# Softmax weights of a selected-token attention: turned by TensorE into a group bank instead of by a transfer

### What does this kernel compute?

```python
def reference(x, ...):           # x: 16 x 2048 x 1024, f32
    # layer 1: linear attention of every token (cumulative k v^T state)
    x = x + layernorm(linear_attention(layernorm(x)))
    # layer 2: 512 tokens of a sequence, picked by a router, get attention and a gated MLP
    h = layernorm(x)
    idx = top_k(h @ w_router, 512)
    q, k, v = split(rmsnorm(h[idx], g1) @ W_qkv.T)          # 16 heads of 64
    att = softmax(causal(q @ k.T / 8))                        # 512 x 512 a head
    o = att @ v
    x_attn = o @ W_out.T
    h2 = rmsnorm(h[idx] + x_attn, g2)
    x_ff = (silu(h2 @ W1.T) * (h2 @ W2.T)) @ W3.T
    h[idx] = h[idx] + x_attn + x_ff
    return x + layernorm(h)
```

### What was edited?

The turning transfer of SyncE is taken out. A new kind of group, `("p", u)`, turns the weights of unit `u` on TensorE (2 (qt + 1) matmuls with the identity) into a group bank as bf16, at the head of the groups of step `u + 2`; VectorE copies them to the buffer that the transfer wrote, after the row maximum of step `u + 2`. ScalarE's exponentials wait for the turn of four units before instead of the transfer. The last two units are turned at the head of the tail. The 16 picks at step 3 move ahead of the step's groups.

```diff
 def step_groups(u):
-    r = []
+    r = [("p", u - 2)] if u >= 2 else []
...
 def tail_groups():
+    r = [("p", 62), ("p", 63)]
...
-    if _k[0] in ("op", "t"):
+    if _k[0] in ("op", "t", "p"):          # copied out by VectorE
...
-            def turn_p(u):
...
-                e.dma_start_transpose(
-                    pt[b][u % LAG].ap(0, (128, 2 * (qt + 1)), (1, 128)),
-                    pb[b][u % LAG].c(0, 256 * (qt + 1))).then_inc(s_pT[u % LAG], 16)
...
+            def keep_weights(u):           # VectorE
+                b, qt, pair = unit(u)
+                key = ("p", u)
+                e.wait_ge(s_g, GI[key] + 1)
+                w = 256 * (qt + 1)
+                e.tensor_copy(pt[b][u % LAG].c(0, w),
+                              pj[BANK[GI[key]]].bitcast(BF16)[:, 0:w]).then_inc(s_evv, 1)
...
                 row_max(u)
+                if u >= 2:
+                    keep_weights(u - 2)
...
                 if u >= LAG:                # ScalarE, exps
-                    e.wait_ge(s_pT[u % LAG], 16 * (u // LAG))
+                    e.wait_ge(s_g, GI[("p", u - LAG)] + 1)
...
+                elif kind == "p":           # TensorE, group
+                    b, qt, pair = unit(key[1])
+                    e.wait_ge(s_exp, key[1] + 1)
+                    for k in range(2 * (qt + 1)):
+                        r = e.matmul(dst.bitcast(BF16)[:, k * 128:(k + 1) * 128],
+                                     pb[b][key[1] % LAG].c(k * 128, 128),
+                                     identb.c(0, 128), start=True, stop=True,
+                                     is_transpose=True)
...
-                e.wait_ge(s_pT[u % LAG], 16 * (u // LAG + 1))   # TensorE, weighted
+                wait_evicted(e, ("p", u))
...
-            for u in range(NU - LAG, NU):
+            for u in range(NU - LAG, NU - 2):
                 weighted(u)
             for key in tail_groups():
                 group(key)
+                if key[0] == "p":
+                    weighted(key[1])
```

More of the change, by code:

```diff
@@ L82, in tail_groups @@
 def tail_groups():
-    r = [("op", 1, 2, 0), ("op", 1, 2, 1), ("o", 1, 3), ("u", 0, 16), ("op", 1, 3, 0),
+    r = [("p", 62), ("p", 63)]
+    r += [("op", 1, 2, 0), ("op", 1, 2, 1), ("o", 1, 3), ("u", 0, 16), ("op", 1, 3, 0),
          ("op", 1, 3, 1), ("u", 0, 17), ("u", 0, 18), ("h", 1, 2), ("u", 0, 19),
@@ L363, in build_program @@
             sem("s_fden"), sem("s_fon"))
-        s_pT = [sem(f"s_pT{i}") for i in range(LAG)]
         s_lg, s_rs, s_bs, s_y = sem("s_lg"), sem("s_rs"), sem("s_bs"), sem("s_y")
@@ L471, in sync_program @@
                     store_row(n - 2)
-            def turn_p(u):
[L474 to L480, removed]
-                e.dma_start_transpose(
-                    pt[b][u % LAG].ap(0, (128, 2 * (qt + 1)), (1, 128)),
-                    pb[b][u % LAG].c(0, 256 * (qt + 1))).then_inc(s_pT[u % LAG], 16)
[L485 to L491, removed]
+            for m in (30, 31):
+                store_row(m)
+            e.wait_ge(s_sc, 32)
+            e.dma_start(out=g2bc.c(0, 1024), in_=g2_in[:, :]).then_inc(s_fc, 16)
             for i in range(3):
@@ L1130, in vector_program @@
                         make_h2(1, qt)
+            keep_weights(62)
+            keep_weights(63)
             weigh(22)
@@ L1432, in scalar_program @@
                 for key in step_groups(u):
-                    if key[0] not in ("op", "t"):
+                    if key[0] not in ("op", "t", "p"):
                         evict(key)
@@ L1449, in scalar_program @@
                     rms(1, key[2])
-                if key[0] != "op":
+                if key[0] not in ("op", "p"):
                     evict(key)
@@ L1776, in tensor_program @@
                     rank_sums(30, pj[2], 16, True)
+                if u == 3:
+                    for c in range(16):
+                        pick(1, c, gm, pj[2], 48)
                 for key in step_groups(u):
@@ L1784, in tensor_program @@
                     rank_sums(31, pj[2], 32, False)
-                if u == 3:
-                    for c in range(16):
-                        pick(1, c, gm, pj[2], 48)
                 if u >= LAG:
                     weighted(u - LAG)
-            for u in range(NU - LAG, NU):
+            for u in range(NU - LAG, NU - 2):
                 weighted(u)
```

### Where does the old version spend its time?

One profiled execution on the slowest core, in us unless ns is written; L12 is line 12 of the kernel. 1 busy time (PEld: TensorE's weight loads), 2 busy tenths in 40 slices (PEclk: granted clock), 3 DMA queues, 4 the chain that ended last, 5 costly groups with the idle time before them and its releaser, 6 DMA issues.

```text
span 1309.8 us, 22556 instructions; the slowest of 8 cores (1294.1 to 1309.8 us)
## 1 busy us (share of the span) xinstructions
PE 1036.1 (79%) x6618; PEld 507.0 (39%) x6724; DVE 729.2 (56%) x1640; ACT 576.1 (44%) x1199; POOL 356.5 (27%) x597
## 2 busy tenths in 40 slices
PE   2798779798878788887799876658666869999994
PEld 1343444344434344443344333334233434444441
DVE  3444677677677677675567655574254551044353
ACT  2564454546454546453355232246256444333111
POOL 3000134635353446355346311211010002013000
PEclk9799788889888889887788788769787989999997
DMA  9942446444435364424344950657962235855011
GB/s 232 171 95 59 104 101 117 89 106 102 94 85 109 65 123 96 89 50 89 89 90 93 153 110 17 115 132 136 102 140 49 51 71 96 141 86 151 17 65 48
DMA packets 135208, 128.63 MB, mean 98 GB/s; under 512 B 106118, under 2 KB 106630, under 8 KB 134320
## 3 DMA queue, kind: packets, MB, share of 16 engines
q1 hardware_dynamic: 116688, 76.60, 28.5%
q0 software_dynamic: 17824, 50.33, 20.6%
q10 hardware_dynamic: 576, 0.24, 0.1%
HBM read 114.56 MB, written 20.97 MB: 103 GB/s over the span
## 4 chain that ended last, share of the span: by engine, by line
PE 61%; DVE 14%; issue 9%; DMA 6%; ACT 5%; POOL 2%; SPq 1%; DVEq 1%; ACTq 0%; POOLq 0%
PE pj L1492 18%; PE pOO L1582 11%; PE pj L1550 11%; PE pj L1500 6%; DMA arena<-arena 3%; PE pj L1803 2%; DVE arena L876 2%; PE pj L1534 2%; PE pXY L1567 2%; PE pOO L1803 1%; PE pXY L1803 1%; DVE arena L814 1%; SPq L481 1%; DMA arena<-out,arena 1%; DVE arena L849 1%
## 5 line engine op out<-in xcount | busy, mean ns | idle before, releaser
L1492 PE MATMUL pj<-arena 128*128 128x512 bf16 x1242 | 297.1, 395 | 8.0 <-issue 5.2
L1492 PEld LDWEIGHTS pj<-arena 128*128 128x128 bf16 x1280 | 125.3, 101 | 158.2 <-issue 42.1
L1582 PE MATMUL pOO<-arena 128*128 128x512 bf16 x482 | 152.0, 467 | 18.6 <-DVE arena L834 14.0
L1500 PE MATMUL pj<-arena 128*128 128x512 bf16 x630 | 161.4, 405 | 2.8 <-ACT arena L1244 1.4
L1550 PE MATMUL pj<-arena 128*128 128x512 bf16 (+1 forms) x687 | 158.4, 386 | 6.5 <-ACT arena L1263 2.1
L534 POOL TENSOR_TENSOR arena<-arena 128x1 f32<-128x1 f32 x32 | 6.1, 191 | 394.8 <-DVE arena L797 394.8
L1550 PEld LDWEIGHTS pj<-arena 128*128 128x128 bf16 (+1 forms) x704 | 68.0, 99 | 90.2 <-issue 14.7
L774 DVE TENSOR_TENSOR arena<-pXY,arena 128x512 bf16<-128x512 f32 x128 | 82.0, 682 | 28.1 <-PE pXY L1567 27.6
L1500 PEld LDWEIGHTS pj<-arena 128*128 128x128 bf16 x640 | 63.7, 103 | 78.8 <-issue 26.6
L1209 ACT ACTIVATE arena<-arena 128x1024 bf16<-128x1024 f32 (+1 forms) x40 | 49.6, 1239 | 96.2 <-DVE arena L745 96.2
L1221 ACT ACTIVATE arena<-pj 128x512 f32<-128x512 f32 x128 | 75.9, 593 | 35.8 <-PE pj L1492 25.9
(11 more groups left out here) (195 smaller groups left out, 1649.0 us busy)
## 6 DMA issues: line engine op xcount, KB each, us to landing
arena<-x_in SPq DMA_DIRECT2D x64, 512.0 KB, 5.3
out<-arena SPq DMA_DIRECT2D x32, 512.0 KB, 2.9
arena<-w POOLq DMA_DIRECT2D x23, 256.0 KB, 5.1
arena<-w POOLq DMA_DIRECT2D x10, 512.0 KB, 18.8
arena<-w POOLq DMA_DIRECT2D x5, 1024.0 KB, 22.1
arena<-aqk POOLq DMA_DIRECT2D x16, 256.0 KB, 12.5
arena<-fqk POOLq DMA_DIRECT2D x16, 256.0 KB, 7.6
arena<-av POOLq DMA_DIRECT2D x2, 1024.0 KB, 28.8
```

The lines of the kernel that those rows point to most:

```text
L1492: r = e.matmul(dst[:, 0:512], wa.c(key[2] * 1024 + k * 128, 128), xlnT.c(base + k * 512, 512), start=(k == 0), stop=(k == 7))
L1500: r = e.matmul(dst[:, 0:512], xlnT.c(base + k * 512 + (key[1] % 4) * 128, 128), wa.c(16384 + key[2] * 4096 + k * 512, 512), start=(k == 0) ...
L1582: r = e.matmul((pO5, pO6)[hf][:, 0:512], oT.c(k * 128, 128), wo.c(k * 1024 + hf * 512, 512), start=(k == 0), stop=(k == 7))
```

### What were the times without the change?

| | before |
|---|---|
| time, median of 3 runs | 1309.22 us (1303.55 to 1343.42) |
| profiled execution, its own time | 1311.31 us |
| its span (slowest core) | 1309.8 us |
| TensorE / VectorE / ScalarE busy, whole span | 1036.1 / 729.2 / 576.1 us |
| softmax stage, 840 to 1075 us | 235 us |
| TensorE / VectorE / ScalarE busy in it | 156.52 / 124.39 / 116.80 us |
| granted TensorE clock in it | 0.82 |
| granted TensorE clock from 1075 to 1300 us | 0.99 |

### Did it help?

The kernel needs nearly the same time, 0.39% more.

The changed kernel takes 1310.41 us (median of 17 runs) against 1305.99 us for the kernel before in the same comparison: a ratio of 1.0039, 95% interval 1.0029 to 1.005. It is a little slower, where 1294 us was forecast.

A forecast was written before the change was run, and what follows sets the result against it. The prediction took turning transfers as the worst holes in the second layer's softmax chain: -28 us for removing them, +15 us for turns and copies, a little more for a higher clock, giving 1294 us, range 1268 to 1316.

The forecast's parts named there:

- the sum: Softmax stage of the second layer: -28 us for removed transfers, +15 us for added work, giving -13 us.
- 28 us removed: 64 turning transfers gone from the softmax stage: 17 us, about 7 and about 4 us saved in three holes.
- the added cost: Turns and copies where nothing waits for transfers: 12 us charged in the 65 us stretch, 3 us earlier.
- TensorE's turns: Two to eight turns per unit on TensorE, 0.46 us for eight, about 19 us in all.
- VectorE's copies: 64 copies on VectorE, about 1.1 us for a full one, some 45 us in all.
- The strongest way to the other side: Every group after a turn waits for VectorE's copy behind mask and maximum, about 0.8 us in most units: 1330 us.
- The first hole: Turning transfer holding the chain 23.10 us; its 41 us stretch was to run in about 24, saving 17.
- the second hole: Turning transfer holding the chain 14.37 us; about 7 us saved, since some group work must be done anyway.
- the end of the stage: Turning transfer holding the chain 4.63 us at the end of the softmax stage; about 4 us saved.

### Why was the prediction wrong?

**The forecast was 1294 us, 15 us under the 1309.22 us that it started from; the kernel became slower by 0.39% (interval 0.29% to 0.50%).** The range of 1268 to 1316 us held the time, the direction was wrong.

**The main cause: the turns take places in the alternation of two banks, and so leave successive groups of matmuls one bank.** Before, each group took the bank that the last one did not have, so a group could run while ScalarE copied out the one before. A turn at the head of each step takes one place, so the first group of a step gets the bank of the last group of the step before, where both steps have groups: by the program's list 39 of the stage's 81 groups follow the group before them in its bank, and none did before. Such a group waits for ScalarE's copy of the last one, which stands in ScalarE's queue behind the exponentials of the step's unit, and those wait for VectorE's mask and maximum. The step becomes a loop through three engines: 3.06 us between two groups where 2.22 us were enough before and without turns. Shown by putting this order of banks alone back into a kernel with neither turns, copies nor transfers: 1281.94 us became 1297.36 us, and the softmax stage (first exponential to the end of the last, median of the 8 cores) went from 229.3 to 245.1 us. That is 15.4 us, more than half of the 28 us that turns and copies cost together (1310.41 against 1281.94 us), and TensorE's waits for ScalarE's copies rose by 17.2 us with it. From the other side: with nearly all the time of turns and copies left out, but their places in the banks kept, the kernel took 1303.34 us, so 21 of the 28 us stay.

**What of the sum failed.** The sum was 28 us removed and 15 added; measured, with each kernel against before in its own comparison, it was 21.7 removed and 26 added. The step that was taken wrong is the added cost, 15 us, as TensorE's and VectorE's time, with the bank only as something that VectorE's copy holds. The wait of groups for ScalarE's copies of other groups, which cost 15.4 us when the order of banks was put in alone, stood in it at nothing.
- TensorE's turns were sized at 19 us, from 0.46 us for eight, and measured 31.1 us busy. The 0.46 us was the part that eight such turns have in the chain of before; they were busy for 0.61 us. But their time was not what set the pace: with 256 of the 320 turns left out the kernel took 1309.08 us. What they no longer filled was waited for (TensorE's time not busy in the stage, on core 3: 56.8 us with all turns, 68.7 with one a unit).
- VectorE's copies were sized at 45 us and measured 30.8; cut to 128 columns each, the kernel took 1300.83 us, 9.6 us less. They are a part of the price; in the stage the 8.1 us saved is about what the order of banks leaves over (253.5 - 245.1 = 8.4 us), but that they are the same microseconds is not shown, and the parts do not simply add: with one turn and a short copy together it took 1303.34 us, no less than with short copies alone.
- The strongest way to the other side, as forecast, was that groups wait for VectorE's late copy, about 0.8 us in most units. Such waits came, but smaller: TensorE waited 13.9 us for VectorE's copies in the stage, 3.5 of them before weighted sums. What the order of banks alone brings is a wait for ScalarE's copy of another group, which the change does not touch at all. In the changed kernel that wait is mostly out of sight, because the turns run in it.

**The gain was too high as well.** Taking the transfers out was put at 28 us. The kernel with no turning of any kind took 1281.94 us against 1303.65: 21.7 us. The first hole gave 14.8 us of 17 (units 24 to 28 took 35.7 us with transfers, 20.9 without), the stretch with the second hole 3.0 of 7 (units 28 to 36: 30.9 to 27.9 us), and the end of the stage 3.6 of 4 (239.6 us from the last exponential to the end before, 236.0 with no turning, medians of the 8 cores). A long wait of the chain is worth only what is left of it when the next limit is met: in units 24 to 28 without transfers TensorE was busy for 19.00 of 21.00 us (core 3).

**What was right.** The transfers did hold the stage up, TensorE's granted clock rose with the holes gone (0.85 to 1.00 in units 24 to 28 of core 3), and the change cost time where no long transfer had been waited for: units 12 to 24 took 39.4 us before and 45.8 after.

**A side effect that the forecast did not have.** The first four units take 32.4 us against 29.4, and 31.8 still with no turns at all, so 2.4 us of it are not the turns'. The traces of core 3 show where most of that lies. The 16 picks, matmuls of 5 columns with waits between them, now stand ahead of 16 group matmuls of 512 columns. Before, those 16 took 3.63 us at a granted clock of 1.00; behind the picks, in the kernel with no turning, they took 5.73 us at 0.62, a mix of the two levels of 1.2 and 2.4 GHz (first before, then that kernel: stretch, length, busy us of PE, PEld, DVE, ACT and POOL, granted clock, DMA share, GB/s):

```profile
828.26:831.89 3.63, 3.63 (x25) 1.74 (x24) 1.84 (x5) 0.29 (x1) 0.00 (x0) 1.00 0.89 179
```

```profile
832.81:838.54 5.73, 5.73 (x22) 2.04 (x20) 1.17 (x7) 1.21 (x3) 2.99 (x3) 0.62 0.29 87
```

The move of the picks was not tried by itself.

**What stays open.** No run has the turns' full time with the groups alternating and no other price. On core 3 the changed kernel's stage is 24.2 us longer than with no turning, and TensorE is busy 24.6 us longer in it: so with the banks put right the turns' time could become the limit in its turn. How the rest of the 28 us divides between copies and waits for turns is not settled to the microsecond.

### What carries over to other kernels?

Before putting a new user into banks that rotate, write down which bank each old user gets: one more user per step can turn double buffering into single without any new wait in the code. A change that adds work to an engine costs that time only if the engine is what the loop waits for; find the loop in the chain of waits, then price its links. And price a hole in the chain by a run that leaves the work out, or by the busiest engine inside it, not by its length.

### What did the runs show of the hardware?

VectorE copied 256, 512, 768 and 1024 bf16 columns from a group bank in 282, 415, 547 and 682 ns, about 0.52 ns for each further column; ScalarE's copy of 1024 took 1022 ns. VectorE's maximum over f32 scores, read from the banks that TensorE writes them to, took 425 ns for 256 columns and 1225 for 1024, about 1.04 ns for each further column. The Trainium skill ("VectorE: DVE Perf Modes", section "Why PSUM operands drop a tier") says that an operand in PSUM allows the doubled rate for 16-bit data and only the single one for fp32. These rows agree, though they set a copy against a maximum; no run here has VectorE copy f32 out of such a bank by itself.

The stage took 244.4 to 256.8 us on the 8 cores before, and 245.0 to 245.1 us in the run with neither transfers nor turns and the banks of the changed kernel. That the transfers make the difference is not shown: in the changed kernel, without them, six cores took 253.5 to 253.7 us and two 259.6 and 259.8. Next to eight matmuls of 512 columns (1.89 us) eight turns were busy for 0.62 us at a granted clock of 1.00. Of six turns' 0.51 us, 0.28 was free where TensorE would else have waited for a bank.
